# A gated-scan and ternary feed-forward layer on eight cores: arrays of the last stage in halves, and another order in the DMA queues

## What was changed

- The down-stage operands `B..`, `T..` of a block become two halves of 8 of the 16 chunks each, at other addresses; of block 0, `B11`, `B12`, `B22` now lie in sets 0 (free after round 60), `B21`, `T1`, `T2` in sets 2 (free after round 62), and `Wd0`, `Wd1` in sets 1 (free after round 61).
- `comb` has a third buffer.
- `load_wd` and the loads of `x` for the rounds move from SyncE's queue to ScalarE's; `Wd0` and `Wd1` are loaded in round 62, `Wd2` and `Wd3` after round 63; the loads of `Wd` are described as F32.
- In SyncE's queue `turn_x` comes after the loads and stores of a round, `store_down` ahead of `turn_b`; `B21` of block 0 moves from round 62 to 63; block 1's `turn_b` come after all `store_q`.
- `x_sums` move from the first part of a round to behind `c22`.

```diff
+COMB2 = 212832 - 896
-        comb = [at(f"comb{j}", [128, 7, 128], FP8, 182272 + 896 * j) for j in range(2)]
+        comb = [at(f"comb{j}", [128, 7, 128], FP8, o) for j, o in enumerate((182272, 183168, COMB2))]
-        Wd = [at(f"Wd{m}", [128, 16, 7, 128], FP8, o) for m, o in enumerate((24576, 67584, 86016, 100352))]
-        B11 = [at(f"B11_{j}", [128, 16, 256], F16, o) for j, o in enumerate((0, 114688))]
-        B12 = [at(f"B12_{j}", [128, 16, 256], F16, o) for j, o in enumerate((43008, 122880))]
-        B22 = [at(f"B22_{j}", [128, 16, 256], F16, o) for j, o in enumerate((8192, 131072))]
-        B21 = [at(f"B21_{j}", [128, 16, 256], F16, o) for j, o in enumerate((51200, 139264))]
-        T1 = [at(f"T1_{j}", [128, 16, 256], F16, o) for j, o in enumerate((16384, 147456))]
-        T2 = [at(f"T2_{j}", [128, 16, 256], F16, o) for j, o in enumerate((59392, 155648))]
-        T4 = [at(f"T4_{j}", [128, 16, 256], F16, o) for j, o in enumerate((172032, 163840))]
+        Wd = [at(f"Wd{m}", [128, 16, 7, 128], FP8, o) for m, o in enumerate((14336, 57344, 86016, 100352))]
+        def halves(name, *offsets):
+            return [[at(f"{name}_{b}{h}", [128, 8, 256], F16, o) for h, o in enumerate(two)]
+                    for b, two in enumerate(offsets)]
+        B11 = halves("B11", (0, 4096), (114688, 118784))
+        B12 = halves("B12", (43008, 47104), (122880, 126976))
+        B22 = halves("B22", (8192, 51200), (131072, 135168))
+        B21 = halves("B21", (28672, 32768), (139264, 143360))
+        T1 = halves("T1", (71680, 75776), (147456, 151552))
+        T2 = halves("T2", (36864, 79872), (155648, 159744))
+        T4 = halves("T4", (172032, 176128), (163840, 167936))
...
 # SyncE's queue, rounds
-                if n == 2 and i < PAIRS - 1:
-                    for t in range(2):
-                        turn_x(i + 1, t)
                 if 4 <= r <= 25:
                     load_sum(2 * r - 6)
...
                     store_q(r - 5, 1)
-                if r == 61 or r == 62:
+                if 30 <= r <= 61:
+                    store_down(2 * r - 60)
+                    store_down(2 * r - 59)
+                if n == 2 and i < PAIRS - 1:
+                    for t in range(2):
+                        turn_x(i + 1, t)
+                if r >= 61:
                     e.wait_ge(pe_p[3], 2 * r)
...
                     turn_b(0, 1, 1, B22, b22_in)
+                if r == 63:
                     turn_b(0, 1, 0, B21, b21_in)
-                if r == 63:
-                    load_wd(0, 63)
-                    load_wd(1, 63)
-                if 30 <= r <= 61:
-                    store_down(2 * r - 60)
-                    store_down(2 * r - 59)
...
-                if n == 2 and i < PAIRS - 2:
-                    for t in range(2):
-                        load_ffn_x(2 * i + 4 + t)
...
 # SyncE's queue, after the rounds
-            load_wd(2, 64)
-            load_wd(3, 64)
             store_dp(PAIRS - 1)
             for r in range(60, 64):
                 store_q(r, 0)
                 store_q(r, 1)
-                if r == 60:
-                    e.wait_ge(hid[11], ROUNDS)
-                    e.wait_ge(hid[12], ROUNDS)
-                    e.wait_ge(hid[22], ROUNDS)
-                    turn_b(1, 0, 0, B11, b11_in)
-                elif r == 61:
-                    turn_b(1, 0, 1, B12, b12_in)
-                elif r == 62:
-                    turn_b(1, 1, 1, B22, b22_in)
-                else:
-                    turn_b(1, 1, 0, B21, b21_in)
+            for k in (11, 12, 22):
+                e.wait_ge(hid[k], ROUNDS)
+            turn_b(1, 0, 0, B11, b11_in)
+            turn_b(1, 0, 1, B12, b12_in)
+            turn_b(1, 1, 1, B22, b22_in)
+            turn_b(1, 1, 0, B21, b21_in)
...
 # VectorE, rounds
-                    else:
-                        x_sums(nxt, True)
-                        x_sums(nxt, False)
...
                 c22(r, UP)
+                if nxt and n == 3:
+                    x_sums(nxt, True)
+                    x_sums(nxt, False)
                 hidden(r, 11)
...
 # ScalarE
+            def load_ffn_x(i):
+                j = i % 2
+                e.wait_ge(dve_xq, i - 1)
+                e.dma_start(out=xin[j][:], in_=d_x[i * 128:(i + 1) * 128, :]).then_inc(x_in[j], 16)
+            def load_wd(m, rounds):
+                e.wait_ge(pe_p[3], 2 * rounds)
+                for j in range(3):
+                    e.wait_ge(wd_out[j], 16 * ((16 * (m + 1) + 2 - j) // 3))
+                e.dma_start(out=Wd[m][:].rearrange("p c a n -> p (c a n)").bitcast(F32),
+                            in_=d_wq[m].rearrange("p c a n -> p (c a n)").bitcast(F32)).then_inc(wd_in[m], 16)
...
                 if r == 62:
+                    load_wd(0, 62)
+                    load_wd(1, 62)
                     scale_rows(0)
...
                 silu(r, 21)
+                if n == 2 and i < PAIRS - 2:
+                    for t in range(2):
+                        load_ffn_x(2 * i + 4 + t)
             hidden_round(59, 0)
             silu(63, 12)
             hidden_round(59, 1)
+            load_wd(2, 64)
+            load_wd(3, 64)
```

More of the change, by code:

```diff
@@ L312, in build_program @@
         dpall = small("dpall", NT)
+        assert sm["o"] <= COMB2
+        sm["o"] = COMB2 + 896
         assert sm["o"] <= 212832, sm["o"]
@@ L347, in build_program @@
         dp_out = sem("dp_out")
-        wds_in, wd_out = [sem(f"wds_in{j}") for j in range(2)], [sem(f"wd_out{j}") for j in range(2)]
+        wds_in, wd_out = [sem(f"wds_in{j}") for j in range(2)], [sem(f"wd_out{j}") for j in range(3)]
         act_dabs, dve_dabs = sem("act_dabs"), sem("dve_dabs")
         act_dround, dve_dclip, pool_dt = sem("act_dround"), sem("dve_dclip"), sem("pool_dt")
+        DOWN_UNITS = 64
         wd_in = [sem(f"wd_in{m}") for m in range(4)]
@@ L462, in store_down @@
                 e.wait_ge(pool_dt, 4 * (u + 1))
[L463 to L469, removed]
+                e.dma_start(out=d_wq[m][:, c, :, :], in_=comb[u % 3][:]).then_inc(wd_out[u % 3], 16)
             def turn_b(b, kh, half, dest, landed):
@@ L475, in turn_b @@
                 for c in range(4):
-                    e.dma_start_transpose(dest[b % 2][:, 4 * c:4 * c + 4, :],
+                    e.dma_start_transpose(dest[b % 2][c // 2][:, 4 * (c % 2):4 * (c % 2) + 4, :],
                                           d_q[i, kh][:, c * 512:(c + 1) * 512]).then_inc(landed, 16)
@@ L625, in down_weight_sums @@
             def down_weight_sums(u):
-                a11, a12, a21, a22, p5, p6, p3 = (comb[u % 2][:, a, :] for a in range(7))
+                a11, a12, a21, a22, p5, p6, p3 = (comb[u % 3][:, a, :] for a in range(7))
                 n = 4 * u
@@ L871, in down_clip @@
                 e.wait_ge(act_dround, u + 1)
-                if u >= 2:
-                    e.wait_ge(wd_out[u % 2], 16 * (u // 2))
+                if u >= 3:
+                    e.wait_ge(wd_out[u % 3], 16 * (u // 3))
                 low = wds[u % 2][:].bitcast(I16).rearrange("p (q n two) -> p q n two", q=4, two=2)[:, :, :, 0]
-                e.tensor_scalar(comb[u % 2][:, 0:4, :], low, 1.0, -1.0, OP.min, OP.max,
+                e.tensor_scalar(comb[u % 3][:, 0:4, :], low, 1.0, -1.0, OP.min, OP.max,
                                 saturate=False).then_inc(dve_dclip, 1)
@@ L968, in q_sums @@
                 for k in range(2):
-                    c0 = slice(8 * k, 8 * k + 8)
-                    e.tensor_tensor(out[j][:, c0, :], a[j][:, c0, :], c[j][:, c0, :], op).then_inc(done, 1)
+                    e.tensor_tensor(out[j][k][:], a[j][k][:], c[j][k][:], op).then_inc(done, 1)
             def out_sum(dd, k):
@@ L1282, in out_keep @@
                     for j in range(2):
-                        e.wait_ge(wd_out[j], 16 * 32)
+                        e.wait_ge(wd_out[j], 16 * ((DOWN_UNITS + 2 - j) // 3))
                     for t in range(2):
@@ L1500, in down_product @@
                     for c in range(16):
-                        mm = e.matmul(pb[bank][:, h * 256:(h + 1) * 256], w[:, c, D_SIDE[p], :], rhs[:, c, :],
+                        mm = e.matmul(pb[bank][:, h * 256:(h + 1) * 256], w[:, c, D_SIDE[p], :], rhs[c // 8][:, c % 8, :],
                                       start=(h == 0 and c == 0 and p in (1, 2, 5)), stop=(c == 15),
```

## The program it belongs to

```python
xn = layernorm(x)                                  # x: 4096 x 1024 for one core
g, v, d = xn @ Wg + bg, xn @ Wv + bv, xn @ Wd + bd # 1024 -> 1024
a = 0.001 + 0.998 * sigmoid(d)
h = linear_scan(sigmoid(g) * tanh(v), a)           # h[t] = a[t] * h[t-1] + ..., along tokens

# weights rounded to -1, 0, 1 times one scale; activations to 8 bits with one scale per token
bitlinear = lambda z, w: act_quant(z) @ weight_quant(w).T
gate = silu(bitlinear(xn, w_gate))                 # 1024 -> 4096
up   = bitlinear(xn, w_up)
out  = x + h + bitlinear(gate * up, w_down)        # 4096 -> 1024
```

## The kernel as it stood

| | before |
|---|---|
| time, median of 2 runs | 1765.41 us (1764.55 to 1766.27) |
| the profiled execution's own time | 1774.63 us |
| its span, slowest core (core 3) | 1773.1 us; all cores 1720.7 to 1773.1 |
| granted TensorE clock, core 3 | 0.951 of full speed over the span |
| busy: PE, DVE, ACT, POOL | 89%, 69%, 54%, 30% |
| TensorE idle ahead of the products, rounds (L1455) | 85.8 us, of it 46.1 behind ACT Vg |
| TensorE idle ahead of the products, down stage (L1501) | 17.1 us (B) and 24.5 us (T) |
| DVE L875 (`comb`) idle before | 54.7 us, behind the stores to `scr_wd` |
| chain that ended last | PE 52%, DMA 17%, DVE 10%, issue 6%, ACT 6%, SPq 6% |
| DMA, 1380 to 1401 us | 208 GB/s; granted clock 0.52 |

### Profiler output for the unedited kernel

One profiled execution on the slowest core, in us unless ns is written; L12 is line 12 of the kernel. 1 busy time (PEld: TensorE's weight loads), 2 busy tenths in 40 slices (PEclk: granted clock), 3 DMA queues, 4 the chain that ended last, 5 costly groups with the idle time before them and its releaser, 6 DMA issues.

```text
span 1773.1 us, 30821 instructions; the slowest of 8 cores (1720.7 to 1773.1 us)
## 1 busy us (share of the span) xinstructions
PE 1570.9 (89%) x8870; PEld 874.0 (49%) x8870; DVE 1230.4 (69%) x1789; ACT 958.8 (54%) x1332; POOL 523.5 (30%) x716
## 2 busy tenths in 40 slices
PE   5888988987789889999987989899986499999998
PEld 2333433433334334444433434344435388888887
DVE  4644786889988779998966878788863344454543
ACT  4576868575657667777765777677762000000000
POOL 0221222232113223333544556556531110010100
PEclk9999989999899999999988999999988799999999
DMA  9999577556447876785777787677599899998972
GB/s 301 290 270 288 157 203 235 172 172 212 127 84 165 138 108 159 165 155 113 142 156 111 142 150 148 113 152 147 125 151 228 176 189 170 155 194 159 188 161 72
DMA packets 303157, 298.94 MB, mean 169 GB/s; under 512 B 197648, under 2 KB 238992, under 8 KB 302480
## 3 DMA queue, kind: packets, MB, share of 16 engines
q1 hardware_dynamic: 282320, 244.39, 60.1%
q0 software_dynamic: 20096, 52.44, 16.1%
q10 hardware_dynamic: 576, 0.15, 0.0%
HBM read 177.35 MB, written 91.24 MB: 151 GB/s over the span
## 4 chain that ended last, share of the span: by engine, by line
PE 52%; DMA 17%; DVE 10%; issue 6%; ACT 6%; SPq 6%; POOL 2%; DVEq 0%; ACTq 0%; POOLq 0%
PE pb L1455 27%; PE pb L1501 19%; PE pb L1538 6%; SPq L476 5%; DMA wds<-wdown 4%; DMA scr_q<-qtr 4%; DMA xnT<-tr 4%; DMA scr_wd<-comb 2%; DVE hx L1031 2%; ACT H L1275 1%; DMA xin<-x 1%; POOL qtr L650 1%; DMA wsum<-wdown 1%; DVE sg L1024 1%; DVE Wu L796 1%
## 5 line engine op out<-in xcount | busy, mean ns | idle before, releaser
L1455 PE MATMUL pb<-Wg,xc 128*128 128x512 fp8e4 x1792 | 475.9, 389 | 85.8 <-ACT Vg L1243 46.1
L1455 PE MATMUL pb<-Wu,xc 128*128 128x512 fp8e4 x1792 | 472.2, 387 | 0.2 <-issue 0.2
L1538 PE MATMUL pb<-xnT,Wa 128*128 128x512 bf16 x1536 | 359.2, 396 | 17.5 <-ACT sg L1323 14.5
L1455 PEld LDWEIGHTS pb<-Wg,xc 128*128 128x128 f16 x1792 | 176.0, 99 | 314.2 <-issue 118.5
L1455 PEld LDWEIGHTS pb<-Wu,xc 128*128 128x128 f16 x1792 | 178.6, 100 | 223.0 <-issue 20.0
L650 POOL TENSOR_SCALAR qtr<-H 128x1024 f16<-128x1024 f32 x128 | 135.5, 1059 | 457.8 <-ACT H L1275 364.2
L1538 PEld LDWEIGHTS pb<-xnT,Wa 128*128 128x128 bf16 x1536 | 154.4, 102 | 208.1 <-issue 48.1
L1501 PE MATMUL pb<-B,Wd 128*128 128x256 f16 x2048 | 232.4, 275 | 17.1 <-DMA Wd<-scr_wd 14.3
L1289 ACT ACTIVATE o<-pb 128x512 f32<-128x512 f32 x48 | 28.7, 597 | 381.2 <-PE pb L1501 347.8
L1501 PEld LDWEIGHTS pb<-B,Wd 128*128 128x128 fp8e4 x2048 | 201.5, 99 | 43.5 <-issue 18.9
L1268 ACT ACTIVATE H<-H,dxg 128x512 f32<-128x512 f32 x192 | 137.5, 716 | 111.5 <-DVE H L901 63.1
(11 more groups left out here) (103 smaller groups left out, 1931.1 us busy)
## 6 DMA issues: line engine op xcount, KB each, us to landing
xin<-x SPq DMA_DIRECT2D x64, 512.0 KB, 8.0
scr_q<-qtr SPq DMA_DIRECT2D x128, 256.0 KB
slot<-wup SPq DMA_DIRECT2D x28, 1024.0 KB, 8.3
slot<-wgate SPq DMA_DIRECT2D x24, 1024.0 KB, 14.0
scr_hT<-hx POOLq DMA_DIRECT2D x64, 256.0 KB, 5.7
scr_hT<-xT POOLq DMA_DIRECT2D x64, 256.0 KB
wds<-wdown SPq DMA_DIRECT2D x64, 256.0 KB
hy<-scr_hT POOLq DMA_DIRECT2D x64, 256.0 KB, 5.0
```

The lines of the kernel that those rows point to most:

```text
L1455: mm = e.matmul(pb[bank][:], xc[i % 2][:, X_SIDE[p], c * 128:(c + 1) * 128], w[:, W_SIDE[p], c * 512:(c + 1) * 512], start=(c == 0 and p i ...
L1538: mm = e.matmul(bank[:], Wa[:, t * 1024 + c * 128:t * 1024 + (c + 1) * 128], xnT[b % 2][:, c, :], start=(c == 0), stop=(c == 7))
```

## Timing with the edit

Change in run time: +1.6%.

The changed kernel takes 1807.73 us (median of 11 runs), the kernel before 1775.05 us over 10 runs in all. The ratio is 1.0159 (95% interval 1.0098 to 1.0219): it became slower by about 28 us; whether that is more than 2% stays open.

A forecast was written before the change was run, and what follows sets the result against it. TensorE was taken as nearly full up to the hand-over, with waits for weights and row stores there. The sum was 1765 - 25 - 12 = 1728 us; it predicted 1729 us, range 1704 to 1752.

The forecast's parts named there:

- 25 us at the hand-over: Down stage start: last row store issued near 1367 instead of 1389.88, second gap ending near 1376, about 25 us sooner.
- 12 us in the rounds: Rounds before the down stage: third buffer, reordered loads and sums save about a third of TensorE's 38.6 us wait.
- costs ScalarE something: Rounds: issuing x loads from ScalarE's queue was expected to cost that engine something, with no size given.
- the second gap: TensorE's 24.53 us gap before the product at 1400.93; forecast to end near 1376 with stores ahead of transposes.
- later work to hide: Down stage: block 1's transposes start about 10 us later, a delay later work was expected to hide.
- The other side: Strongest case for slower: late x sums and block 1's late transposes, about 1785 us; slower by over 2% had chance 0.06.
- late x sums: Rounds: x sums at a round's end hold up the next round's products by some 3 us in each of 15 pairs.
- block 1's late transposes: Down stage, in the case for slower: these transposes, issued after the stores, give the 25 us back.
- a wait of 12.27 us: TensorE's wait for the down weights before the first down product; forecast to vanish with loads in round 62.

## Afterwards

### Why the prediction was wrong

The prediction was 1729 us (1704 to 1752), from two gains: about 25 us at the hand-over to the down stage and about 12 us in the rounds. The kernel became 28 us slower.

**The main cause is one line of the change that the prediction took for small: the loads of x in the rounds were moved from SyncE's queue to ScalarE's.** With the three moves of x work undone (transposes, loads, sums), the mean span of a core fell from 1781.9 +- 2.7 to 1754.0 +- 2.3 us (1749.2 +- 1.9 before); with the loads alone put back and everything else as changed it was 1741.5 +- 6.0 us. The prediction had said that issuing these loads "costs ScalarE something", and its sum has no term for it: the cost was sought on the engine that issues, and it lay in the DMA.

What the trace shows of the mechanism: before, in SyncE's queue, the two loads of 512 KB were issued 5.1 us after the first of the two x transposes and 2.5 us before the second had landed; in the changed kernel, from ScalarE's queue, they were issued 2.4 us after the first and 12.2 us before the second had landed (medians over the cores, rounds 7 to 29), and ran beside the transposes and the next weight loads. Between 550 and 850 us in core 1 a transpose landed 3.8 us after its issue before (median), 13.2 us in the changed kernel, 5.8 us with the loads put back; ScalarE's wait for the next weights (`wsum`) went 2.3, 32.5, 12.4 us, and of these three TensorE waited for the transposed x (`xc`) in the changed kernel alone, 14.6 us. The Trainium skill, "DMA: Bandwidth & Descriptors", section "Queues, rings and completion order", says that SyncE's and ScalarE's queues feed the same 16 DMA engines, which take turns between them; the trace agrees, with 13.2 against 3.8 us for the transposes.

Three limits. Issuing the loads early is not the cause, as before they were issued 9.5 us into the third round of four and in the changed kernel 10.6 (median, rounds 8 to 24); but the change also issues the transposes later in that round (7.3 us into it, 4.1 before), and loads from ScalarE's queue with early transposes were not run. The loss shows clearly in rounds 5 to 30 (313.6 us with the loads put back, 324.9 in the changed kernel); in rounds 30 to 61 the profiled execution with the loads put back still took 436.2 us (442.9 changed, 423.3 before), so where the rest of it lies is open. And the loss hangs on another transfer: with the store of the scales replaced (last section) and the loads still on ScalarE's queue, rounds 5 to 30 took 310.0 us.

**The 12 us in the rounds.** They were argued from 54.6 us that VectorE waits for stores of the weight sums, and 38.6 us that TensorE waits behind ScalarE. The third buffer did cut the first to 23.1 us, but VectorE then waited 31.9 us for ScalarE, which waited for the loads of the weights, 49.9 us (38.8 before); TensorE's wait behind ScalarE grew to 51.5 us. Taking the buffer away again changed the mean core span by -4.3 us with an error of about that size; the third buffer had moved the stall from the second to the third round of each four. A wait that a slow DMA causes was taken for a lack of buffers: with the store of the scales replaced, the wait for the weights' loads fell from 49.9 to 0.3 us, that of TensorE from 51.5 to 4.4, and the one for the stores of the weight sums was gone (core 1).

**The 25 us at the hand-over.** Counted from the end of the rounds the size was right: the product after the second gap began 71.5 us after the rounds' last products in the profiled core before (1400.93 - 1329.4), and 45.6 us in the changed kernel (1404.94 - 1359.34, where the down products start at once). Two bills were left out. First, the weight load of round 62 runs beside block 0's transposes: eight of them took 27.79 us in the slowest core (18.66 before), and TensorE stood 18.02 us in the last round (2.75 before); in the mean over the cores that gap grew by 15.1 us, about what the wait for the weights had been (10.7 to 18.2 us). With those weights loaded after the rounds the gap was 1.80 us in core 1, and 15.41 us of waiting for weights came back. Second, the prediction expected later work to hide that block 1's transposes start later. It did not: the last of these transposes was through the queue 72.8 us after the rounds' end before and 71.8 us here (mean over the cores), so they gained next to nothing, and TensorE, which got there sooner, had to wait (9.21 us in core 1, for VectorE, which had waited 24.55 us for them). In the mean over the cores the second unit's first output copy came 27 us sooner after the rounds' end (70.4 to 43.2 us), the fourth's only 13 (118.9 to 106.1): units 1 to 3 took 14.2 us longer. So the last stage changed alone stands at 0.9997 (0.9933 to 1.0061).

**The other side** was put at 1785 us, by late x sums (3 us in each of 15 pairs) and by block 1's late transposes giving the 25 us back; by its own terms it comes to 1728 + 45 + 25 = 1798. The direction came true. Of the reasons, the late sums cost nothing that shows: with them left as changed and only the loads put back, the kernel is not slower than before. Block 1's transposes did give back about half of the gain.

### What to carry to other kernels

A load moved to another engine's queue is not free bandwidth: ask which transfers it now runs beside that it used to follow, and look at their time from issue to landing, not at the issuing engine alone. A gap in TensorE closed by starting a transfer earlier must be checked against what that transfer meets there; here a wait of 12.27 us went, and 18.02 us came one round earlier. When VectorE waits for a buffer because a store lands late, see first why the store is late.

### What the runs showed that I had not expected

The store of the scales, 1 KB in 256 elements of 4 bytes, stalls the DMA of a core. In the changed kernel, core 1, it is issued here (SyncE's queue), and the windows around it read (core: us, busy of the engines, clock, DMA share, GB/s):

```profile
1182.42 0.38 SPq L450 DMA_DIRECT2D scr_dp<-dpall  x1
```

```profile
1170.00:1182.00 12.00, 12.00 (x58) 5.40 (x56) 11.43 (x18) 8.22 (x12) 7.30 (x12) 1.00 0.54 131
1182.00:1200.00 18.00, 15.24 (x68) 6.15 (x66) 14.67 (x20) 12.90 (x18) 8.12 (x13) 1.00 1.26 41
```

For 18 us the DMA engines are full and move 41 GB/s. With a store of two rows of 512 bytes that hold ones in its place, the changed kernel's mean core span fell by 99 us to 1682.6, and TensorE was busy 343.42 of 350 us from 850 to 1200 us in core 1 (301.02 in the changed kernel, 315.76 before). The Trainium skill, "DMA: Bandwidth & Descriptors", section "Specifications", names 512 bytes as the smallest transfer at full rate, and says that smaller ones become a read-modify-write. What goes on in the memory no run here shows; the trace shows that the packets of other transfers are slow behind this store: those of 2048 bytes took 1.28 us in the mean of these 18 us, 0.17 us in the 12 us before. What the same edit does to the kernel before was not tried, nor the x loads on SyncE's queue without this store. But with the loads on ScalarE's queue and without it rounds 5 to 30 took 310.0 us, where the kernel before took 314.4, and TensorE was busy 249.53 of 250 us from 600 to 850 us in core 1: without this stall the moved loads can cost little there.
